# The maxima of the FFN weight's columns are taken from a second, transposed copy of the weight; three groups of loads get other issue times

### Which function is being tuned?

```python
def fake_quant(x, bits, axes):
    qmax = 2.0 ** (bits - 1) - 1.0
    amax = jnp.max(jnp.abs(x), axis=axes, keepdims=True)
    scale = jnp.where(amax > 0, amax / qmax, jnp.ones_like(amax))
    q = jnp.clip(jnp.round(x / scale), -qmax, qmax) * scale
    return x + jax.lax.stop_gradient(q - x)
...
def _L0_attn_ref(embedded, Wk, Wq, Wv):      # causal attention, one head of 2048
    K = jnp.einsum('bse,ae->bsa', embedded, Wk)
    Q = jnp.einsum('bse,ae->bsa', embedded, Wq)
    V = jnp.einsum('bse,ae->bsa', embedded, Wv)
    scores = jnp.einsum('bqa,bka->bqk', Q, K) / jnp.sqrt(jnp.float32(A))
    ...
    out = jnp.einsum('bqk,bka->bqa', probs, V)
    return jnp.round(out * 10000.0) / 10000.0

def _L0_ffn_ref(x, kernel, bias):
    bq = fake_quant(bias, RHS_BITS, -1)
    xq = fake_quant(x, LHS_BITS, -1)
    kq = fake_quant(kernel, RHS_BITS, 0)     # one scale for each column
    y = jnp.einsum('bsd,df->bsf', xq, kq)
    y = y + bq[None, None, :]
    y = jax.nn.relu(y)
    return fake_quant(y, LHS_BITS, -1)

xn = _layernorm(x, axis=-1)
x = x + _L0_attn_ref(xn, ...) + _L0_ffn_ref(xn, ...)
```

### What does the change do?

- The host hands over the FFN weight a second time, transposed (`fkt`: 16 slabs, a column of the weight on each partition). One reduction over 2048 elements then gives a slab's column maxima, so the transpose of partial maxima (line 751) goes. Only the maximum is spread and transposed, in one transpose instead of two; reciprocal and both scales are taken behind it, on 128x128.
- The slabs themselves now have two buffers in place of four, and the transposed slabs have the other two. The GpSimd queue loads one slab of each kind for each of the 16, and both scale and cast keep their order at other jobs.
- Six slabs of Wq (`load_wq(10)` to `load_wq(15)`): four were issued together after job 32 of stage A and two later; now one is issued after every fourth job from 32 on.
- Q' of group 2 (`load_qp(2)`) was issued behind that of group 1, at the end of stage C; now it is issued ahead of the first ring load of group 2.
- The exponentials of the last two of group 1's four row blocks are issued on ScalarE behind the first and the third copy of transposed probabilities, no longer ahead of all copies.

```diff
     v.xnT = [m.bf16("R", 16 * k, 4 * E) for k in range(2)]
-    v.fk = [m.f32("R", 32 + 8 * k, E) for k in FK_BUF]
+    v.fkt = [m.f32("R", 32 + 8 * k, E) for k in (1, 0)]
+    v.fk = [m.f32("R", 32 + 8 * k, E) for k in (2, 3)]
     v.scb = m.f32("R", 64, E)
     v.stage = [m.bf16("R", 72 + k, 512) for k in range(3)]
-    v.spread = m.f32("R", 75, 256)
+    v.spread = m.f32("R", 75, 128)
+    v.rcb = m.f32("R", 75, 256)[:, 128:256]
...
     d.fker = nc.dram_tensor("fker", [16, 128, 16, 128], F32, kind="ExternalInput").ap()
+    d.fkt = nc.dram_tensor("fkt", [16, 128, E], F32, kind="ExternalInput").ap()
...
     q.wait_ge(s.pC, 64)
     load_qp(1)
-    load_qp(2)
     for r in range(3, len(items)):
         stage, G, part = items[r][0:3]
         if r == 4:
...
             for k in range(2):
                 q.wait_ge(s.xtx[k], 128)
                 q.wait_ge(s.xns[k], 256)
-        if stage == "D" and part == 0 and G == 3:
-            q.wait_ge(s.pH, 4 * OUT_FIRST[2])
-            load_qp(3)
+        if stage == "D" and part == 0 and G >= 2:
+            if G == 3:
+                q.wait_ge(s.pH, 4 * OUT_FIRST[2])
+            load_qp(G)
         if stage != "H":
             ring_load(q, d, u, items[r])
...
-    for n in range(5):
-        cast_xn(n)
-    g.wait_ge(s.pA, 32)
-    for e in range(10, 14):
+    n = 0
+    for e in range(10, 16):
+        while XN_JOB[n] - 2 < 4 * e - 8:
+            cast_xn(n)
+            n += 1
+        g.wait_ge(s.pA, 4 * e - 8)
         load_wq(e)
-    for n in range(5, 10):
-        cast_xn(n)
-    g.wait_ge(s.pA, 44)
-    load_wq(14)
-    cast_xn(10)
-    g.wait_ge(s.pA, 48)
-    load_wq(15)
     def load_fk(z):
-        g.dma_start(out=chunk3(u.fk[z % 4], 128), in_=d.fker[z]).then_inc(s.fk[z % 4], 16)
-
-    for n in range(11, 15):
+        g.dma_start(out=chunk3(u.fk[z % 2], 128), in_=d.fker[z]).then_inc(s.fk[z % 2], 16)
+
+    def load_fkt(z):
+        g.dma_start(out=u.fkt[z % 2], in_=d.fkt[z]).then_inc(s.fkt[z % 2], 16)
+
+    for n in range(n, 15):
         cast_xn(n)
     g.wait_ge(s.anx, 14)
-    load_fk(0)
+    load_fkt(0)
     cast_xn(15)
     g.wait_ge(s.anx, 15)
-    load_fk(1)
+    load_fk(0)
     g.wait_ge(s.anx, 16)
-    load_fk(2)
+    load_fkt(1)
     g.wait_ge(s.ptr, 4 * NT - 2)
     for k in range(2):
         g.wait_ge(s.xns[k], 128)
-    load_fk(3)
-    for z in range(4, 16):
-        g.wait_ge(s.ank, z - 3)
+    load_fk(1)
+    for z in range(2, 16):
+        g.wait_ge(s.dmx, z - 1)
+        load_fkt(z)
+        g.wait_ge(s.ank, z - 1)
         load_fk(z)
-    g.wait_ge(s.ank, 15)
+    g.wait_ge(s.dmx, 16)
...
-        if i % 3 == 2 and i <= 47:
-            z = i // 3
+        if i % 3 == 0 and 3 <= i <= 48:
+            z = i // 3 - 1
             if z == 0:
                 t.wait_ge(s.ident, 16)
-            t.wait_ge(s.dmx, z + 1)
+            t.wait_ge(s.dsc, z + 1)
             bank_free(4 + z % 2)
-            t.transpose(m.bank(4 + z % 2, 128), u.cm[z % 2], u.identf).then_inc(s.pmx, 1)
-        if i % 3 == 1 and 4 <= i <= 49:
-            z = (i - 4) // 3
-            t.wait_ge(s.dsc, z + 1)
-            for h in range(2):
-                p = t.transpose(m.bank(4 + z % 2)[:, 128 + 128 * h:256 + 128 * h], u.spread[:, 128 * h:128 * h + 128],
-                                u.identf)
-            p.then_inc(s.pmx, 1)
+            t.transpose(m.bank(4 + z % 2, 128), u.spread, u.identf).then_inc(s.pmx, 1)
...
-        if i % 3 == 1 and 7 <= i <= 52:
-            z = (i - 7) // 3
+        if i % 3 == 0 and 6 <= i <= 51:
+            z = (i - 6) // 3
             a.wait_ge(s.dfk, z + 1)
-            a.activation(chunk3(u.nk, E)[:, :, 128 * z:128 * z + 128], chunk3(u.fk[z % 4], 128), AF.Copy,
+            a.activation(chunk3(u.nk, E)[:, :, 128 * z:128 * z + 128], chunk3(u.fk[z % 2], 128), AF.Copy,
                          bias=-MAGIC).then_inc(s.ank, 1)
...
+    def exp_row(G, j):
+
+        a.wait_ge(s.dneg, 2 * G + 1 + j // 2)
+        for k, (b, nb, half) in enumerate(exps(G, j)):
+            w = 256 if half else 512
+            h = home(G, b)
+            a.activation(u.sb[:, h:h + nb, j, 0:w], u.s[:, h:h + nb, j, 0:w], AF.Exp,
+                         bias=u.neg[G % 2][:, j:j + 1], scale=RSQ,
+                         accum_out=u.l[G % 2][:, 2 * j + k:2 * j + k + 1]).then_inc(s.aexp, 1)
+
     for stage, G in ORDER:
         places, Ge = p_places(stage, G)
         for i in range(len(places)):
...
                              chunk3(m.bankb(6 + k % 2, 256), 128), AF.Copy).then_inc(s.aE, 1)
             else:
                 a.activation(dst, m.bankb(6 + k % 2, 512), AF.Copy).then_inc(s.aE, 1)
+            if Ge == 1 and i in (0, 2):
+                exp_row(1, 2 + i // 2)
         if stage == "D":
-            for j in range(4):
-                a.wait_ge(s.dneg, 2 * G + 1 + j // 2)
-                for k, (b, nb, half) in enumerate(exps(G, j)):
-                    w = 256 if half else 512
-                    h = home(G, b)
-                    a.activation(u.sb[:, h:h + nb, j, 0:w], u.s[:, h:h + nb, j, 0:w], AF.Exp,
-                                 bias=u.neg[G % 2][:, j:j + 1], scale=RSQ,
-                                 accum_out=u.l[G % 2][:, 2 * j + k:2 * j + k + 1]).then_inc(s.aexp, 1)
+            for j in range(2 if G == 1 else 4):
+                exp_row(G, j)
...
-    def slab_max(z):
-        v.wait_ge(s.fk[z % 4], 16 * (z // 4 + 1))
-        if z >= 2:
-            v.wait_ge(s.pmx, 2 * z - 3)
-        v.tensor_reduce(u.cm[z % 2], u.fk[z % 4].rearrange("p (c f) -> p f c", c=16), axis=AX.X,
-                        op=ALU.max, apply_absolute_value=True).then_inc(s.dmx, 1)
-
     def slab_scales(z, k):
-        v.wait_ge(s.pmx, 2 * z + 1)
-        v.reduce_max(u.colmax, m.bank(4 + z % 2, 128), axis=AX.X).then_inc(s.drd, 1)
-        v.wait_ge(s.drd, z + 1)
+        v.wait_ge(s.fkt[z % 2], 16 * (z // 2 + 1))
+        v.reduce_max(u.colmax, u.fkt[z % 2], axis=AX.X, apply_absolute_value=True).then_inc(s.dmx, 1)
+        v.wait_ge(s.dmx, z + 1)
+        v.scalar_tensor_tensor(u.colm2, u.colmax, 0.0, u.colmax, op0=ALU.is_equal, op1=ALU.add).then_inc(s.dch, 1)
+        v.wait_ge(s.dch, k + 1)
         if z == 0:
             v.wait_ge(s.xto, 16 * NT)
-        v.scalar_tensor_tensor(u.colm2, u.colmax, 0.0, u.colmax, op0=ALU.is_equal, op1=ALU.add).then_inc(s.dch, 1)
-        v.wait_ge(s.dch, k + 1)
-        v.reciprocal(u.colrec, u.colm2).then_inc(s.dch, 1)
-        v.tensor_scalar(u.spread[:, 128:256], u.ones, u.colm2, 1.0 / 127.0, op0=ALU.mult, op1=ALU.mult)
-        v.wait_ge(s.dch, k + 2)
-        v.tensor_scalar(u.spread[:, 0:128], u.ones, u.colrec, 127.0, op0=ALU.mult, op1=ALU.mult).then_inc(s.dsc, 1)
-        return k + 2
+        v.tensor_scalar(u.spread, u.ones, u.colm2, None, op0=ALU.mult).then_inc(s.dsc, 1)
+        return k + 1
     def slab_quant(z, k):
-        x = chunk3(u.fk[z % 4], 128)
-        v.wait_ge(s.pmx, 2 * z + 2)
+        x = chunk3(u.fk[z % 2], 128)
+        am = m.bank(4 + z % 2, 128)
+        v.wait_ge(s.fk[z % 2], 16 * (z // 2 + 1))
+        v.wait_ge(s.pmx, z + 1)
         if z == 0:
             v.wait_ge(s.nxs, 16 * NT)
-        v.tensor_copy(u.scb[:, 128 * z:128 * z + 128], m.bank(4 + z % 2)[:, 256:384])
-        v.tensor_tensor(x, x, m.bank(4 + z % 2)[:, 128:256].rearrange("p (o f) -> p o f", o=1).broadcast_to(
-            [128, 16, 128]), op=ALU.mult).then_inc(s.dch, 1)
+        v.reciprocal(u.rcb, am).then_inc(s.dch, 1)
+        v.tensor_scalar(u.scb[:, 128 * z:128 * z + 128], am, 1.0 / 127.0, None, op0=ALU.mult)
         v.wait_ge(s.dch, k + 1)
+        v.tensor_scalar(u.rcb, u.rcb, 127.0, None, op0=ALU.mult).then_inc(s.dch, 1)
+        v.wait_ge(s.dch, k + 2)
+        v.tensor_tensor(x, x, u.rcb.rearrange("p (o f) -> p o f", o=1).broadcast_to([128, 16, 128]),
+                        op=ALU.mult).then_inc(s.dch, 1)
+        v.wait_ge(s.dch, k + 3)
         v.tensor_scalar(x, x, MAGIC, None, op0=ALU.add).then_inc(s.dfk, 1)
-        return k + 1
-
-    slab_max(0)
-    slab_max(1)
+        return k + 3
+
+    k = slab_scales(0, k)
     for z in range(16):
-        k = slab_scales(z, k)
-        if z + 2 < 16:
-            slab_max(z + 2)
         k = slab_quant(z, k)
+        if z + 1 < 16:
+            k = slab_scales(z + 1, k)
...
+    fkt = fk
     fk = np.ascontiguousarray(fk.reshape(16, 128, 16, 128).transpose(2, 1, 0, 3))
+    fkt = np.ascontiguousarray(fkt.T.reshape(16, 128, E))
```

More of the change, by code:

```diff
@@ L44 @@
 B_BANKS = (0, 1, 2, 3, 6, 7)
-FK_BUF = (1, 2, 0, 3)
 class Names:
@@ L101, in buffers @@
     v.colmax = m.const(1)
-    v.colrec = m.const(1)
     v.colm2 = m.const(1)
-    v.cm = [m.const(128), m.const(128)]
     v.ones = m.const(128)
@@ L159, in semaphores @@
     s.xnT = [sem("xnT%d_loaded" % k) for k in range(2)]
-    s.fk = [sem("fk%d_loaded" % k) for k in range(4)]
+    s.fk = [sem("fk%d_loaded" % k) for k in range(2)]
+    s.fkt = [sem("fkt%d_loaded" % k) for k in range(2)]
     s.bias = sem("bias_loaded")
```

(5 more changed lines are left out.)

### What does the profiler show before the change?

The page is one execution under the profiler, slowest core; times in us unless marked ns, Lnnn a source line. Parts: engine busy times, 40 slices in busy tenths (PEclk is TensorE's granted clock), DMA queues, the critical chain, the costliest instruction groups (busy, mean ns, idle before and its releaser), DMA issues.

```text
span 1488.1 us, 20149 instructions; the slowest of 8 cores (1469.2 to 1488.1 us)
## 1 busy us (share of the span) xinstructions
PE 1436.1 (97%) x7616; PEld 701.1 (47%) x7616; DVE 665.6 (45%) x1104; ACT 394.4 (27%) x480; POOL 192.8 (13%) x218
## 2 busy tenths in 40 slices
PE   5999898999999999999998999999999999999998
PEld 2445444544444444444453554444444444454443
DVE  0056576547875147676751401266630112550036
ACT  0036555523323223434441311021101000520100
POOL 3012111100000033434320000001110000110010
PEclk9999999999999999999999999999999999999999
DMA  9987978745453166696569944597776546997693
GB/s 146 168 208 226 237 235 255 242 160 177 148 177 124 64 226 226 204 333 212 193 204 332 321 176 170 133 179 241 264 246 232 205 170 118 222 302 263 148 181 125
DMA packets 84062, 304.84 MB, mean 205 GB/s; under 512 B 6912, under 2 KB 31616, under 8 KB 69248
## 3 DMA queue, kind: packets, MB, share of 16 engines
q0 software_dynamic: 23264, 117.48, 32.1%
q1 hardware_dynamic: 33824, 135.73, 27.9%
q10 hardware_dynamic: 26880, 50.34, 9.6%
HBM read 270.01 MB, written 75.50 MB: 232 GB/s over the span
## 4 chain that ended last, share of the span: by engine, by line
PE 85%; DMA 8%; ACT 2%; issue 2%; DVE 2%; POOL 1%; ACTq 0%; DVEq 0%; SPq 0%; POOLq 0%
PE pspool L873 15%; PE pspool L814 15%; PE pspool L854 15%; PE pspool L768 14%; PE pspool L741 14%; PE pspool L718 7%; DMA xnTo<-pool 2%; PE pspool L703 2%; DMA pool<-wq 2%; PE pspool L677 2%; DMA pool<-xnTx 2%; PE pspool L832 1%; ACT pool L894 1%; PE pspool L793 1%; DMA pool<-fker 1%
## 5 line engine op out<-in xcount | busy, mean ns | idle before, releaser
L814 PE MATMUL pspool<-pool 128*128 128x512 bf16 (+1 forms) x1152 | 239.3, 370 | 5.7 <-DMA pool<-xnTx 5.7
L873 PE MATMUL pspool<-pool 128*128 128x512 bf16 x1024 | 229.8, 379 | 0.0
L741 PE MATMUL pspool<-pool 128*128 128x512 bf16 x1024 | 227.2, 381 | 0.0
L768 PE MATMUL pspool<-pool 128*128 128x512 bf16 x1024 | 223.6, 379 | 0.0
L854 PE MATMUL pspool<-pool 128*128 128x512 bf16 (+3 forms) x1152 | 218.4, 352 | 0.0
L814 PEld LDWEIGHTS pspool<-pool 128*128 128x128 bf16 x1152 | 112.7, 98 | 128.2 <-issue 9.4
L718 PE MATMUL pspool<-pool 128*128 128x512 bf16 x768 | 171.3, 381 | 0.4 <-ACT pool L908 0.4
L1148 DVE TENSOR_SCALAR_CACHE_REDUCE pool<-pspool 128x512 f32<-128x512 f32 x56 | 38.7, 692 | 274.2 <-PE pspool L814 274.2
L854 PEld LDWEIGHTS pspool<-pool 128*128 128x128 bf16 x1152 | 108.9, 98 | 109.9 <-issue 0.2
L741 PEld LDWEIGHTS pspool<-pool 128*128 128x128 bf16 x1024 | 100.6, 98 | 116.1 <-issue 2.2
L768 PEld LDWEIGHTS pspool<-pool 128*128 128x128 bf16 x1024 | 99.5, 98 | 117.3
(11 more groups left out here) (84 smaller groups left out, 1031.8 us busy)
## 6 DMA issues: line engine op xcount, KB each, us to landing
pool<-xnS SPq DMA_DIRECT2D x36, 1024.0 KB, 10.1
pool<-wv POOLq DMA_DIRECT2D x24, 1024.0 KB, 14.3
pool<-xnTo SPq DMA_DIRECT2D x20, 1024.0 KB, 6.1
pool<-xnTx SPq DMA_DIRECT2D x20, 1024.0 KB, 8.6
pool<-xo SPq DMA_DIRECT2D x16, 1024.0 KB, 9.5
pool<-fker POOLq DMA_DIRECT2D x16, 1024.0 KB, 6.6
pool<-xx POOLq DMA_DIRECT2D x16, 1024.0 KB, 7.9
pool<-xo POOLq DMA_DIRECT2D x16, 1024.0 KB, 15.3
```

What stands on the lines that cost most here:

```text
L741: p = t.matmul(chunk3(m.bank(b), 128), u.m[c][:, 128 * e:128 * e + 128], chunk3(u.xnT[G % 2], E)[:, :, 128 * c:128 * c + 128], start=c == ...
L768: p = t.matmul(m.bank(b), u.nxl[n % 4][:, 128 * c:128 * c + 128], u.nk[:, E * c + 512 * f:E * c + 512 * f + 512], start=c == 0, stop=c == ...
L814: p = t.matmul(chunk3(m.bank(bk, 256 if half else 512), 128), lhs, rhs, start=c == 0, stop=c == NCH - 1)
L873: p = t.matmul(m.bank(bk), u.pv[g % 2][:, 512 * c + 128 * j:512 * c + 128 * j + 128], wv[:, 512 * c:512 * c + 512], start=c == 0, stop=c = ...
```

### How long did it take before?

| what | before |
|---|---|
| time, median of the runs | 1489.71 us |
| the profiled execution's own time | 1489.69 us |
| its span, slowest core (all cores) | 1488.1 us (1469.2 to 1488.1) |
| TensorE matmuls busy | 1436.1 us, 97% |
| VectorE busy | 665.6 us, 45% |
| ScalarE busy | 394.4 us, 27% |
| GpSimd busy | 192.8 us, 13% |
| data moved by DMA | 304.84 MB, mean 205 GB/s |
| chain that ended last | TensorE 85%, DMA 8%, ScalarE 2%, issue 2%, VectorE 2% |

### What did the forecast say?

TensorE, busy 97% of the span, was taken as the bound, so only its waits and small transposes could be regained: 6 + 5 + 2 + 4 = 17 us off 1489.7 gives 1473 us, range 1460 to 1491 us.

### What happened to the run time?

Faster: a run takes 0.82% less time than it did.

The changed kernel takes 1475.59 us (median; 1488.57 us for the kernel before, executed beside it). The ratio of the two is 0.9918, 95% interval 0.9903 to 0.9932: 0.8% faster, some 12 us. One caution for all that follows: now and then an execution ran with a low granted clock on a whole die (0.81 to 0.94, where 0.99 is usual); the ratios leave these out, and the medians given here, some of which hold them, would move by less than half a microsecond without them.

What follows compares the result with a forecast made beforehand.

Steps and rivals of the forecast that it cites:

- stage B: FFN-weight slab work in stage B: fewer transposes and a vanished wait for the spread scales, about 6 us less.
- the three other gains: Forecast outside stage B: 5 us from earlier keys, 2 us from reordered exponentials, 4 us in stage A.
- first half: Stage B: one of three transposes per slab stays, 16 x 0.21 us, about 3.4 us saved.
- second half: Stage B: TensorE's one wait for the spread scales, 2.4 us, should go because VectorE's chain for a slab gets shorter.
- counter-case: Stage B: late slabs hold up TensorE's transpose some 3 us in each of 16, about 1538 us; slower by over 2%: 0.06.
- Stage D: Stage D: TensorE's 5.7 us wait for keys shrinks as one Q' load ahead of them moves away; 5 us less.
- the exponentials: Transposes of probabilities: their 2.2 us wait for ScalarE goes with the reordered exponentials; counted as 2 us in the sum.
- Stage A: Stage A: four Wq slabs issued at once crowd stores that ScalarE waits for; 4 us of 18.0 us of waits saved.

### Why was the prediction right in its sum and wrong in one term?

The prediction was 1473 us, in 1460 to 1491 us; measured were 1475.6 us. That the sum came so close is partly luck: of 17 us forecast, stage B missed by 9.4 us, and the three other gains were together 5.4 us larger than forecast. The kernel is faster because three side moves took waits off TensorE: Q' of group 2 was loaded later (with that load put back alone, stage D of groups 0 and 1 went from 63.4 to 71.0 us and the ratio to the kernel before from 0.9918 to 0.9959), Wq's slabs were spread (with the burst put back alone, stage A went from 212.1 to 217.0 us), and two exponentials moved behind copies (put back alone, F of group 0 went from 20.5 to 23.7 us by the median). The largest part of the change, the transposed copy of the FFN weight, gave nothing as it stands: with the old slab work put back and all else kept, the ratio was 0.9901, and its interval overlaps that of 0.9918.

**Stage B, forecast at 6 us less, measured 3.4 us more: this step failed.** Its first half was right. One transpose for each slab in place of three gives 10.48 us for three jobs, where they took 10.69 us, and 16 times 0.21 us is 3.4 us. The second half was that the wait of 2.4 us would go because VectorE has less to do for a slab. It has: VectorE's busy time in the stage fell from 129.6 to 122.3 us. But the wait of 2.4 us was that of the slowest core. Two others had shorter ones and five had none, so the median stage had none to give back. And it hung on a load that came late, not on VectorE's work. In the kernel before, the slab issued beside a 2.1 MB load took 11.3 us to land, where 6.5 us is the median (first row). VectorE stood idle for it for 6.52 us (second row: start us, us, what, idle before and its releaser), and TensorE then waited 2.4 us for VectorE:

```profile
DMA to landing us min/median/max: 5.4/6.5/11.3
```

```profile
425.13 3.63 DVE L1058 TENSOR_REDUCE pool<-pool 128x128 f32<-128x2048 f32 x1 [6.52 <-DMA pool<-fker]
```

In the changed kernel such waits stand on every core. VectorE (the same view) meets the first of the two late slabs so:

```profile
356.88 0.29 DVE L1060 TENSOR_SCALAR pool<-pool 128x128 f32<-128x128 f32 x1
363.16 0.96 DVE L1070 RECIPROCAL pool<-pspool 128x128 f32<-128x128 f32 x1 [5.99 <-DMA pool<-fker]
...
366.95 1.23 DVE L1078 TENSOR_SCALAR pool<-pool 128x2048 f32<-128x2048 f32 x1
368.85 2.29 DVE L1054 TENSOR_REDUCE pool<-pool 128x1 f32<-128x2048 f32 x1 [0.67 <-DMA pool<-fkt]
371.24 0.16 DVE L1056 SCALAR_TENSOR_TENSOR pool<-pool 128x1 f32<-128x1 f32 x1
371.50 0.28 DVE L1060 TENSOR_SCALAR pool<-pool 128x128 f32<-128x128 f32 x1
```

It stands idle 5.99 us for a slab (3.24 us for the slab before it), scales it, waits 0.67 us more for the next transposed slab, and only then makes the spread for which TensorE has waited 2.96 us. Both late loads were issued at 351.9 and 352.4 us, 4 us behind a 2.1 MB load of transposed rows on the sync queue, which stage B issues after its job 16 (the same view, with the queues and GpSimd):

```profile
348.29 0.36 SPq L446 DMA_DIRECT2D pool<-xnTo  x1
...
351.86 0.53 POOL L583 DMA_DIRECT2D pool<-fker  x1 [8.53 <-ACT pool L930]
...
352.38 0.53 POOL L586 DMA_DIRECT2D pool<-fkt  x1
```

Job 32 brings another such load, issued together with the slab's at 407.35 us, and there the wait is 4.00 us. A third, at the stage's start (292.97 us), had a transposed slab beside it that took 14.45 us to land, but TensorE did not need that slab yet. With the two loads issued in quarters, one after every third job, with the same bytes and the same two buffers, the slowest core's wait fell from 7.0 to 0.7 us and stage B from 230.0 to 222.9 us; the kernel took 0.9874 of the time of the kernel before. Stage B is then 3.7 us shorter than before the change, about what the transposes save, so the transposed copy does pay in stage B once these loads are spread. The old slab work with spread loads was not run; at 10.69 us for three jobs its stage B would be 226.3 us without any wait, by estimate. The Trainium skill, DMA: Bandwidth & Descriptors, "Queues, rings and completion order", says that each DMA engine takes turns between the queues that have work for it. The trace agrees as far as it shows this: beside the large load on another queue a transposed slab took 16.4 and 17.4 us to land, 9.7 us at the median.

Another remedy was not tried. The buffer of the transposed slab issued at 352.38 us had been free since its reduction ended at 345.41 us. GpSimd's queue issued the other kind of slab first, and for that it waited for ScalarE's cast (the 8.53 us in the row above).

The prediction's counter-case was the right mechanism at the wrong extent: a slab that lands late holds up TensorE's transpose by some 3 us. It does, by 2.96 and 4.00 us on this core, but for 2 slabs and not for 16.

**Stage D, forecast at 5 us less, measured 7.9; the exponentials, forecast at 2.2, measured 4.1.** The mechanisms were right and the sizes too small. The keys' load landed after 15.89 us in place of 24.27 us, and after 25.85 us with the load of Q' alone put back. I priced a wait at its length. Behind these waits TensorE also ran slower for a while. The stretches of the slowest core (us; busy us and count of TensorE's matmuls and weight loads, VectorE, ScalarE and GpSimd; granted clock; DMA share, GB/s), before the change, behind the wait for the keys and around the wait for ScalarE:

```profile
800.60:816.10 15.50, 15.50 (x67) 6.81 (x68) 2.10 (x6) 1.58 (x3) 0.00 (x0) 0.83 1.00 332
...
840.50:848.20 7.70, 5.56 (x34) 3.54 (x35) 2.07 (x3) 4.05 (x7) 0.00 (x0) 0.78 0.86 345
```

and after it, where those waits are missing:

```profile
779.40:795.00 15.60, 15.60 (x73) 7.03 (x73) 3.32 (x11) 2.44 (x6) 3.71 (x5) 1.00 1.00 344
```

By estimate, a granted clock of 0.83 over 15.5 us loses 2.6 us beside the 5.7 us of the wait; 0.78 over 7.7 us loses 1.7 us beside the 2.2. With them both sizes come out: 8.3 us by the slowest core for a median of 7.9, and 3.9 for 4.1. The means lie between the clock's two levels, 1.2 and 2.4 GHz (0.5 and 1.0 are the only values in these traces' records of it): the first 9 matmuls behind the wait for the keys took 4.00 us, 0.44 us each, and such matmuls take 0.22 us at full clock. The Trainium skill, TensorE: Matmul & The Clock Gate, "What's actually happening", describes a gate with two rates that is set by how busy the array has been recently; the trace agrees on the two rates. This is why busy time, and not only idle time, fell. Between the two cores whose rows are shown it fell by 8.2 us: 3.5 in stage B, where 32 transposes are gone, 2.8 in stage D and 1.8 in F of group 0, where the matmuls are the same ones.

**Stage A, forecast at 4 of its 18.0 us of waits, measured 4.4.** The size was right, and that the burst of loads costs it is shown: with the burst put back alone the stage took 4.9 us more. The path was that the burst crowds the stores for which ScalarE waits. This stays open: TensorE's waits for ScalarE fell by the medians from 14.8 to 12.0 us, but ScalarE's own waits for stores did not fall (13.6 us before, 14.2 after). The transposes still wait 14.4 us for ScalarE on core 5; how much of that belongs to ScalarE's own copies was not separated.

### What carries over to other kernels?

Look for what a load shares its time with before changing the work that it feeds: a large load issued at a stage's edge can cost more than the instructions saved there, and issuing it in pieces, spread over several jobs, took the waits away here with the same bytes. A load that is needed late should not be issued in front of one that is needed next. Price a TensorE wait at its length and add the slow matmuls behind it, read from the granted clock of the stretch after it.

### What was not expected of the hardware?

The same wait of 2.20 us, at the same place of the program, is followed by full clock on four cores and by a granted clock of 0.78 over 7.8 us on the other four; it cost 2.4 us there and 4.0 to 4.1 us here. In stage B of the changed kernel a wait of 2.96 us on core 5 left the next 48 matmuls at 10.52 us, as without a wait; at the same place a wait of 2.97 us on core 7 made them 12.00 us, and one of 4.00 us on core 5 made them 11.93 us. So the price of a short wait is not one number: in these traces it lay between 1.0 and 1.9 times the wait.
